# A fused attention and mixture-of-experts layer: later turning of the score maxima, and layer-norm statistics of the later tiles taken ahead of the first projection

**Trace summary.** The page is one execution under the profiler, slowest core; times in us unless marked ns, Lnnn a source line. Parts: engine busy times, 40 slices in busy tenths (PEclk is TensorE's granted clock), DMA queues, the critical chain, the costliest instruction groups (busy, mean ns, idle before and its releaser), DMA issues.

```text
span 886.7 us, 17207 instructions
## 1 busy us (share of the span) xinstructions
PE 817.1 (92%) x5089; PEld 442.3 (50%) x5090; DVE 606.5 (68%) x1187; ACT 493.5 (56%) x1214; POOL 505.4 (57%) x654
## 2 busy tenths in 40 slices
PE   4799987788989989999999999999999999999997
PEld 2366554233333433377888888873343333433444
DVE  2567787888887788755555555557788787888422
ACT  3456542154556557644444444457676767667762
POOL 3556660299989730066666666626878888820000
PEclk9799997699999999999999999999999999999999
DMA  9005554720000141058777877774585555520011
GB/s 235 1 32 175 172 176 150 190 74 18 1 19 1 36 108 37 1 135 258 220 220 245 235 233 231 141 145 76 72 170 90 72 89 72 89 32 1 13 37 48
DMA packets 82624, 96.43 MB, mean 109 GB/s; under 512 B 13660, under 2 KB 74076, under 8 KB 82524
## 3 DMA queue, kind: packets, MB, share of 16 engines
q0 software_dynamic: 19968, 31.47, 19.8%
q1 hardware_dynamic: 45672, 47.10, 18.2%
q10 hardware_dynamic: 16896, 16.78, 5.6%
HBM read 61.11 MB, written 33.82 MB: 107 GB/s over the span
## 4 chain that ended last, share of the span: by engine, by line
PE 77%; DVE 12%; issue 4%; DMA 2%; DVEq 2%; ACT 1%; POOLq 1%; POOL 1%; SPq 0%; ACTq 0%
PE bank L1208 14%; PE bank L1191 13%; PE vector_banks L1283 12%; PE vector_banks L1169 12%; DVE mpart L967 9%; PE bank L1300 6%; PE vector_banks L1061 5%; PE vector_banks L1082 4%; PE bank L1082 3%; PE bank L1061 2%; DMA xn_all<-wexp 2%; PE vector_banks L1228 2%; PE bank L1098 1%; PE vector_banks L1172 1%; PE bank L1194 1%
## 5 line engine op out<-in xcount | busy, mean ns | idle before, releaser
L967 DVE TENSOR_REDUCE mpart<-vector_banks 128x2 f32<-128x1024 f32 (+3 forms) x320 | 329.7, 1062 | 79.1 <-PE vector_banks L1169 48.8
L725 ACT ACTIVATE probs<-bank 128x512 f32<-128x512 f32 (+3 forms) x428 | 212.7, 539 | 123.9 <-PE bank L1191 62.9
L1191 PE MATMUL bank<-turned 108*128 108x512 bf16 (+3 forms) x640 | 201.4, 353 | 7.6 <-DVE turned L989 2.2
L1169 PE MATMUL vector_banks<-turned 96*128 96x512 bf16 (+3 forms) x640 | 185.0, 359 | 14.6 <-DVE mpart L967 13.7
L598 POOL DMA_INDIRECT turned<-normed_rows,tok_i x128 | 125.3, 979 | 122.2 <-PE vector_banks L1061 90.4
L613 POOL DMA_INDIRECT res<-expert_rows,slot_i x96 | 148.8, 1550 | 41.7 <-issue 28.4
L725 ACT ACTIVATE at_first<-bank 128x512 f32<-128x512 f32 (+3 forms) x212 | 105.6, 533 | 67.5 <-PE bank L1194 36.4
L1191 PEld LDWEIGHTS bank<-turned 108*128 108x128 bf16 x640 | 58.2, 97 | 164.0 <-ACT probs L725 71.8
L1283 PE MATMUL vector_banks<-xn_all,probs 128*128 x512 | 135.0, 386 | 3.9 <-issue 1.6
L1208 PE MATMUL bank<-probs,V 128*32 128x512 f32 (+3 forms) x856 | 102.3, 549 | 0.0
L1283 PEld LDWEIGHTS vector_banks<-xn_all,probs 128*128 128x128 f32 x512 | 87.2, 190 | 16.5 <-issue 8.6
(11 more groups left out here) (157 smaller groups left out, 963.0 us busy)
## 6 DMA issues: line engine op xcount, KB each, us to landing
expert_rows<-probs ACTq DMA_DIRECT2D x32, 512.0 KB, 4.2
term_rows<-at_first SPq DMA_DIRECT2D x96, 128.0 KB
turned<-term_rows SPq DMA_DIRECT2D x32, 384.0 KB, 4.9
xn_all<-wexp SPq DMA_DIRECT2D x32, 384.0 KB, 4.0
normed_rows<-xn_all SPq DMA_DIRECT2D x4, 512.0 KB, 5.9
turned<-normed_rows,tok_i POOLq DMA_INDIRECT x128, 3.8
out<-res SPq DMA_DIRECT2D x16, 128.0 KB, 1.7
res<-x SPq DMA_DIRECT2D x1, 1536.0 KB, 10.8
```

Of the source, the lines that this page charges most:

```text
L725: A(PT[v // 2 % 6][:, v % 2, 0:width], bank[A_BANK[step][0]][:, 0:width], ACT.Exp).then_inc(s["scalar_bank_read"], 1)
L967: V.tensor_reduce(mpart[:, t % TPC, 2 * j:2 * j + 2, p], ring[:, :, 0:w], AX.X, ALU.max).then_inc(s["vector_bank_read"], 1)
L1169: last = mm(ring[:, h, 0:w], q_turned(slice(0, KQ), 2 * j + h, t * P, P), k_turned(par, slice(0, KQ), 2 * j + h, p * CH, w), start=True, s ...
L1191: last = mm(ring[:, 0:CH - off], k_turned(parity(g), slice(0, KM), h, kb * P, P), q_turned(slice(0, KM), h, c * CH + off, CH - off), start ...
```

**Timings so far.**

| | before |
|---|---|
| median of three runs | 893.49 us (893.37 to 894.62) |
| the profiled execution | 888.71 us, span 886.7 us |
| busy: PE, PEld, DVE, ACT, POOL | 817.1, 442.3, 606.5, 493.5, 505.4 us |

**Computes.**

```python
def _layernorm(x, axis=-1, eps=1e-05):
    m = jnp.mean(x, axis=axis, keepdims=True)
    v = jnp.var(x, axis=axis, keepdims=True)
    return (x - m) / jnp.sqrt(v + eps)
# attention: 2048 tokens, width 256, 16 heads of 16, causal, rotary
qkv = x @ Wqkv.T
q = q * cos + rotate_half(q) * sin
k = k * cos + rotate_half(k) * sin
scores = jnp.einsum('bhqd,bhkd->bhqk', q, k) * scale
scores = jnp.where(causal[None, None], -jnp.inf, scores)
attn = jax.nn.softmax(scores, axis=-1)
out = jnp.einsum('bhqk,bhkd->bhqd', attn, v)      # then @ Wout.T
# ffn: 32 experts of width 128, 6 for each token, chosen in 4 of 8 groups
act = jax.nn.silu(g) * u
y = jnp.einsum('tei,te,edi->td', act, c, w22)
shared = jax.nn.silu(xf @ sw1.T) * (xf @ sw3.T) @ sw2.T
...
xn = _layernorm(x, axis=-1)
x = x + _L0_attn_ref(xn, ...) + _L0_ffn_ref(xn, ...)
```

**Change tried.** In all groups of heads but the first, the "mt" of a chunk is put seven scores behind the chunk's last "mx" pair in the order, not four. The input's tiles 4 to 7 and 8 to 15 come in two transfers with semaphores of their own, issued behind the weights without a wait and ahead of the rotary tables. Their statistics are taken on VectorE before the loop over tiles, not in its second step; ScalarE's square root for them stands ahead of its first tanh, and its normalising of tiles 4 and later begins one step earlier, two tiles in step 1 and one in each after it.

```diff
+MIDDLE, LAST = slice(QT4, 2 * QT4), slice(2 * QT4, NT)
...
                     order.append(("mc", *step[1:3]))
-                    later.append((at + 4, ("mt", *step[1:3])))
+                    later.append((at + (7 if step[1] else 4), ("mt", *step[1:3])))
...
-            load_x(EARLY)
+            load_x(EARLY, "x_in")
...
+            load_x(MIDDLE, "middle_in")
+            load_x(LAST, "last_in")
             sp.dma_start(cos_sb[:, :, :], cos.rearrange("(t p) n -> p t n", p=P)).then_inc(s["tables_in"], 16)
             sp.dma_start(sin_sb[:, :, :], sin.rearrange("(t p) n -> p t n", p=P)).then_inc(s["tables_in"], 16)
-            sp.wait_ge(s["x_in"], 16)
-            load_x(LATE)
...
+                if t == 0:
+                    act.wait_ge(s["var_ready"], 2)
+                    A(root[:, LATE], var[:, LATE], ACT.Sqrt).then_inc(s["root_ready"], 1)
                 proj_read(t, t % 2, t < 2)
                 if t:
                     hidden_turned(t - 1, (t - 1) % 2, t - 1 < 2)
                 if t == 1:
-                    act.wait_ge(s["var_ready"], 2)
-                    A(root[:, LATE], var[:, LATE], ACT.Sqrt).then_inc(s["root_ready"], 1)
-                if t == 2:
                     act.wait_ge(s["scales_ready"], 2)
-                for n in ((QT4, QT4 + 1, QT4 + 2) if t == 2 else (t + QT4,) if 2 < t < NT - QT4 else ()):
+                for n in ((QT4, QT4 + 1) if t == 1 else (t + QT4,) if 1 < t < NT - QT4 else ()):
                     norm(n)
...
-            def statistics(tiles, part):
-
-                dve.wait_ge(s["x_in"], 16 * part)
-                for t in range(tiles.start, tiles.stop):
-                    V.bn_stats(stat[:, t, :], res[:, t, :])
+            def statistics(tiles, part, pieces):
+
+                for piece, arrived in pieces:
+                    dve.wait_ge(s[arrived], 16)
+                    for t in range(piece.start, piece.stop):
+                        V.bn_stats(stat[:, t, :], res[:, t, :])
...
-            statistics(EARLY, 1)
+            statistics(EARLY, 1, ((EARLY, "x_in"),))
+            statistics(LATE, 2, ((MIDDLE, "middle_in"), (LAST, "last_in")))
             dve.wait_ge(s["ident_made"], 1)
             dve.wait_ge(s["tables_in"], 16 * 2)
...
                 if t >= 2:
                     shared_add(t - 2)
-                if t == 1:
-                    statistics(LATE, 2)
```

More of the change, by code:

```diff
@@ L383, in layer @@
         OVER_Y = (0, 1)
-        names = """x_in w_in tables_in w2_in xn_stored ident_made counts_made
+        names = """x_in middle_in last_in w_in tables_in w2_in xn_stored ident_made counts_made
             var_ready root_ready scales_ready xn_ready qk_ready xT_psum xT_ready proj_done rope_done proj_read act_ready hm_ready hT_psum hT_ready
@@ L403, in _, with load_x @@
         def _(sp):
-            def load_x(tiles):
+            def load_x(tiles, arrived):
                 sp.dma_start(res[:, tiles, :], x[tiles.start * P:tiles.stop * P, :].rearrange("(t p) d -> p t d", p=P)
-                             ).then_inc(s["x_in"], 16)
-            load_x(EARLY)
+                             ).then_inc(s[arrived], 16)
+            load_x(EARLY, "x_in")
             for dst, src, width in ((C_QK, wqkvT, 3 * D), (C_G, sw1T, D), (C_U, sw3T, D), (C_L, gateT, E)):
```

**Estimate beforehand.** TensorE was taken to bound the kernel nearly everywhere, through its idle time and clock. 893.5 - 5.5 (input stage) - 3.5 (attention turnings) = 884.5 us, range 878.5 to 889.5 us.

**Effect.** The kernel needs nearly the same time, 0.44% less.

The changed kernel takes 891.88 us and the kernel before 894.62 us (medians of 11 launches each). One of the eleven launches of the changed kernel took 1173.02 us at a mean granted clock of 0.651, and the ratio leaves it out. That ratio is 0.9956 with a 95% interval of 0.9939 to 0.9973, which is 3.9 us less, where 9 us were forecast; the two medians by themselves lie 2.7 us apart. The profiled launch of the changed kernel has a span of 888.9 us, that of before 886.7 us: the two traces stand the other way round from the times. The profiled launch of the kernel before took 888.71 us, and none of the eleven timed ones less than 893.37 us. So the spans of two single traces don't tell the gain. Stretches of them tell where time is won and lost, and they too differ from launch to launch.

A forecast was written before the change was run, and what follows sets the result against it.

The forecast's parts named there:

- the input stage: First stage: VectorE's idle time takes the statistics; pause 3.2 plus clock 2.9, about 6 us, of which 5.5 counted.
- the later turning of the maxima: Attention: TensorE waits less for VectorE to read a pair of maxima; 3.5 us for twelve turnings.
- its twelve places: Attention: the twelve turnings of maxima over which the forecast counted some 0.3 us each, 3.5 us in all.
- first step: Input stage: with statistics in VectorE's idle time, TensorE's idle 3.17 us until 38.80 us should go.
- The rival on the other side: Input stage: late transfers or tables start rotary step and ScalarE 6 to 8 us later; about 896 us; slower 0.04.
- Second step: Input stage, after the pause: clock 0.56 for 6.5 us against 1.00 loses 2.9 us, which should go too.
- Third step: Whole kernel, unwritten: the input stage's 5.5 us was subtracted in full from the end time of 893.5 us.
- the 0.3 us won for each turning: Attention: two or three more scores ahead of the wait fill some 0.3 us of about 0.6 us.
- The wait for VectorE's reading: Attention, last two groups: weight loads and matmuls of eight turnings idle 8.9 us together, about 0.6 us each turning.
- the two-slot ring: Attention: part of each turning's wait is only this ring being full, which the next pair of maxima meets instead.

**Why the prediction was wrong: it took the gain of the input stage as kept to the end.**

The prediction said 884.5 us, 9 us less: 5.5 us from the input stage and 3.5 us from the later turning of the maxima. The kernel became faster, by 3.9 us (0.9956, interval 0.9939 to 0.9973), and its 891.88 us lie outside the range of 878.5 to 889.5 us.

**What sets the measured gain.** It comes mainly from the input stage, and it falls short of 9 us for three reasons. The input stage gave 4.9 us and not 5.5. The later turning gave 1.9 us over nine of its twelve places and not 3.5 over all. Of the 6.8 us that these two make, only 3.9 arrived (2.4 to 5.5 by the interval); by the traces most of the other 2.9 us is lost at one place near 330 us. With the statistics and transfers moved and the turning left alone the kernel took 0.9953 of before (0.9932 to 0.9975), as little as with both changes; with the turning alone it took 0.9986 (0.9967 to 1.0006). At the place near 330 us GpSimd issues eight indirect gathers of token rows back to back, TensorE pauses beside them in seven of the eight traces that have such a row of gathers (2.42 and 1.37 us in the first trace of the changed kernel), and in the changed kernel its clock then stands for some us at half speed, 1.2 GHz. With those gathers spread over some 36 us, the pause and the half-speed stretch were gone, the way between two marks around the place (VectorE's joining of the row maxima of two chunks of queries) took 46.59 us and not 52.57 us, and the changed kernel took 882.50 us, 0.9887 of before (0.9865 to 0.9910).

**How much of the gain is lost there.** With the gathers spread in both, the change is worth 0.9887 / 0.9954 = 0.9933, about 6.0 us; from the two intervals I reckon about 0.990 to 0.996 for it. The two medians by themselves, 882.50 and 889.53 us, lie 7.0 us apart. With the gathers as they were it is worth 3.9 us, and in a second measurement 3.4 us (0.9962). The difference of some 2.3 us is the likeliest size and not firmly settled, for the intervals overlap. With the row of gathers kept but begun some 26 to 30 us later in both kernels, the change was worth about 5.6 us (0.9935 / 0.9997), though the one trace of the changed kernel had a pause of 1.44 us and half-speed clock behind it. So that the gathers cost the changed kernel time is shown; that the pause and the clock behind it are the whole of the missing gain is not. The kernel before pays for the gathers too: spreading them alone gave it 4.1 us (0.9954, interval 0.9934 to 0.9975).

**The input stage, first step: the statistics fit in VectorE's idle time, and TensorE's pause of 3.17 us goes.** Right. The last of the input landed by 12.7 us, ScalarE's root was taken at 16.68 us ahead of its first tanh, VectorE's first rotary step came at 18.77 us and not at 19.54 us, and the third tile ended 6.1 us earlier on TensorE (41.90 against 48.04 us). The rival on the other side, transfers so late that everything starts 6 to 8 us later, did not happen.

**Second step: the half-speed clock behind that pause costs 2.9 us, and these are won.** Read from one trace, and wrong as a fixed sum. The same pause with the same input stage was followed by a mean granted clock of 0.72, 0.72, 0.86, 0.86 and 1.00 over 36 to 48 us in five traces. In the five traces with the statistics moved it was 1.00. VectorE's first joining of a chunk's maxima came on average at 141.6 us in the first five and at 136.7 us in the other five, a lead of 4.9 us, where 5.5 were counted. The Trainium skill, "TensorE: Matmul & The Clock Gate", section on the HAM clock gate, says that the gate's window runs freely and does not start anew with the kernel, and that one kernel therefore measures differently from run to run; the five clocks behind one and the same input stage fit that.

**Third step, not written down as one: a lead at 48 us is a lead at the end.** This is the step that failed. In the first pair of traces the lead was whole at 320 us (5.85 us) and was 0.23 us at 373 us. On average over the eight traces with the gathers in a row, four with the statistics moved and four without, it shrank from 4.7 to 1.9 us between these two marks; with the gathers spread it stayed (5.9 and 6.3 us). The pause there does not come from the change: the kernel before has it as well (1.66 us in its second trace; 1.44 us when the gathers were begun later, at the same distance behind the first gather as in the changed kernel). What differs is what follows it. In the three traces of the kernel before that had back-to-back gathers, two of them with the pause, the clock stayed at 1.00; in the four with the statistics moved and the gathers back to back it was 0.93, 0.97, 0.93 and 0.93 over 320 to 370 us, or 50 to 53 us for the way in place of 47 to 50 us. The turning alone does not explain the difference, as the statistics alone show it in full. But the kernel with the turning alone, whose clock happened to stay up after 36 us, lost here too (0.97, 50.61 us). That a launch which kept its clock early loses it at this pause would fit these traces; it is a guess, each kernel has one trace or two, and no run tells why it should be so. A rival is that the later turning has a share in it: on one chip the mean granted clock over all timed launches was 0.973 for the kernel before, 0.974 with the statistics alone, 0.972 with the turning alone and 0.971 with both. Both changes together took 889.60 us there and the statistics alone 889.05 us, so the turning brought nothing that could be measured on top of them.

**The turning: 3.5 us.** The mechanism was right and the size wrong. From VectorE's first joining of maxima behind the experts' stage to its last, the traces show 220.0 to 220.3 us in five with the turning four scores behind, and 218.3 to 219.1 us in five with seven: 1.5 us on average, for seven turnings. From the last join of the first group of heads to that of the second group's third chunk of queries, with two turnings, the averages are 73.35 and 72.91 us, 0.4 us more. That makes 1.9 us for nine of the twelve turnings; the others lie where the gathers or the tail cover them. The term that was too large is the 0.3 us won for each turning; 0.2 us was measured. The wait for VectorE's reading ahead of the turnings fell from 8.9 to 5.5 us in TensorE's two queues, so that more of it stayed than I took. That the two-slot ring is full at the later place as well is my reading of it; no run tries another place.

**The end.** In four of the five traces with the statistics moved, the part behind the last join is 1 to 2 us longer, and the first of them shows a clock of 0.69 there; with the gathers spread it is as short as before, 60.9 us. TensorE's two waits there, 0.81 and 0.94 us, are the same in all ten traces, so the longer part is not a new wait; what differs is the clock behind them, which over the 6 us from 876 us was 0.67 to 0.82 in the four longer traces and at full level in those of the kernel before. Whether that comes from the change or from chance was not tried.

**What stays open.** What in the gathers holds the engines up is not shown. In all seven traces with a pause TensorE's next scores started 0.65 or 0.66 us after ScalarE had begun an exponential, so its own wait is most likely one for ScalarE; and ScalarE and VectorE themselves were late with work that TensorE had finished. In the first trace of the changed kernel VectorE began to copy the turned maxima 4.4 us after TensorE had begun to turn them, having stood idle for 4.16 us; in the first trace of the kernel before, without a pause, it did so 1.2 us after. So the question is what delays all three. The DMA view of the changed kernel at 322 to 332 us lists, beside 298 packets of the gathers, one packet each of the two queues that carry instructions. The Trainium skill, "Runtime: NRT & Kernel Launch", section "Instruction fetch mechanics", says that a sequencer fetches its next block of instructions by DMA while it executes the present one, and that this is mostly hidden. The rows do not speak for a late fetch: the two packets lie between 323.5 and 326 us, before the pause begins at 326.6 us, and the first trace of the kernel before, which has no pause, has one of each at about the same distance behind its first gather (5.4 and 7.4 us). No run separates the causes.

**What to carry to other kernels.**

A lead won early may not reach the end: mark the same step in both programs at several points and watch where the lead shrinks. Take what a clock drop costs from several launches, as a pause of one length was followed here by anything from none to most of the next 6.5 us at half speed. Try spreading out indirect gathers that are needed only much later, in place of issuing them in a row beside a busy TensorE: here that was worth 0.5% by itself and 0.7% with the change.

**What the runs showed of the hardware that was not expected.**

Beside eight indirect gathers, one each 1.3 us, TensorE paused for 1.4 us or more in seven of eight traces, while ScalarE and VectorE stood idle too (3.77 and 4.16 us in the first trace of the changed kernel, with work of TensorE's ready for them); the profile names no releaser for TensorE in six of the seven and ScalarE in the other. With one gather each 5 us there was no such pause in two traces. When the row of gathers was begun later, the pause moved with it, and ended 10.7 us behind the first gather with either input stage.
